# Window attention with expert rows on one core: the transposes of xn move ahead of the K projection on TensorE

### What is the reference?

```python
x = x + conv(_ln_c(x))            # x: (16, 128, 128, 128) f32
# conv: attention in windows of 4 x 4 tokens, 4 heads of 32 channels
qkv = xw @ w_qkv                  # 128 -> 3 * 128
attn = softmax(einsum('nqhd,nkhd->nhqk', q, k) * scale)
out = einsum('nhqk,nkhd->nqhd', attn, v) @ w_proj + b_proj
t = _to_tokens(x)                 # (16, 16384, 128)
t = t + ffn(_ln_t(t))             # logits = t' @ gate_w.T + gate_b, softmax over
                                  # tokens, top 8 per expert, experts, scatter-add
```

### What was edited?

In each step TensorE issues the four transposes of xn directly after the product with V, then K, then the four transposes of tn, then Q. Before, the order was K, transposes of xn, Q, transposes of tn. V and the output projection still follow. Each piece keeps its own waits.

```diff
@@ -662,12 +662,6 @@
                         ins.then_inc(pv_done, 1)
-                    if has(QKV):
-                        i = (u - QKV) % 2
-                        pe.wait_ge(xnT_ready, n - QKV + 1)
-                        after(pe, kT_ready, n - QKV)
-                        pe.matmul(ps_k[:, :], w_sb[:, C:2 * C], xnT[i][:, :], start=True, stop=True)\
-                          .then_inc(k_done, 1)
                     if has(XT):
                         pe.wait_ge(xn_ready, n - XT + 1)
                         after(pe, xnT_ready, n - XT)
@@ -679,9 +673,10 @@
                         ins.then_inc(x_turned, 1)
                     if has(QKV):
                         i = (u - QKV) % 2
-                        after(pe, qT_ready, n - QKV)
-                        pe.matmul(ps_q[:, :], w_sb[:, 0:C], xnT[i][:, :], start=True, stop=True)\
-                          .then_inc(q_done, 1)
+                        pe.wait_ge(xnT_ready, n - QKV + 1)
+                        after(pe, kT_ready, n - QKV)
+                        pe.matmul(ps_k[:, :], w_sb[:, C:2 * C], xnT[i][:, :], start=True, stop=True)\
+                          .then_inc(k_done, 1)
                     if has(TT):
                         pe.wait_ge(tn_ready, n - TT + 1)
                         after(pe, tnT_ready, n - TT)
@@ -689,6 +684,11 @@
                         ins.then_inc(t_turned, 1)
+                    if has(QKV):
+                        i = (u - QKV) % 2
+                        after(pe, qT_ready, n - QKV)
+                        pe.matmul(ps_q[:, :], w_sb[:, 0:C], xnT[i][:, :], start=True, stop=True)\
+                          .then_inc(q_done, 1)
```

### Where does the old version spend its time?

How to read it: one execution, slowest core, us unless ns; L and a number is a source line. 1 busy time by engine, 2 the same in 40 slices (tenths; PEclk the granted TensorE clock), 3 DMA queues, 4 the chain that set the end, 5 groups by cost and what they waited for, 6 DMA issues and landing times. The chain is left out here.

```text
span 3812.2 us, 153909 instructions
## 1 busy us (share of the span) xinstructions
PE 3651.2 (96%) x52814; PEld 2810.3 (74%) x52814; DVE 3370.2 (88%) x11799; ACT 3382.3 (89%) x7056; POOL 3058.3 (80%) x3753
## 2 busy tenths in 40 slices
PE   8999999999999999999999999999999999999671
PEld 5777777777777777777777777777777777777441
DVE  7888889988999889998899889998999988998771
ACT  7999999999999999999999999999999999999420
POOL 6888888888898888888888888888888888888516
PEclk9999999999999999999999999999999999999785
DMA  4555555555555555555555555555555555556561
GB/s 133 154 154 149 153 153 155 152 152 153 154 154 152 153 152 157 154 151 152 155 152 154 154 153 154 150 155 154 152 152 156 153 151 152 156 154 181 165 236 45
DMA packets 371966, 583.79 MB, mean 153 GB/s; under 512 B 89052, under 2 KB 90652, under 8 KB 371740
## 3 DMA queue, kind: packets, MB, share of 16 engines
q1 hardware_dynamic: 365648, 571.84, 52.8%
q0 software_dynamic: 4096, 8.32, 0.8%
q10 hardware_dynamic: 1996, 1.52, 0.1%
HBM read 173.05 MB, written 139.33 MB: 82 GB/s over the span
## 5 line engine op out<-in xcount | busy, mean ns | idle before, releaser
L567 POOL TENSOR_SCALAR tn<-arena_a,rstd,nmr 128x128 f32<-128x128 f32 x2048 | 890.9, 448 | 349.7 <-DVE nmr L885 342.1
L755 ACT ACTIVATE arena_b<-arena_d,nmr,rstd 128x128 f32<-128x128 f32 x2048 | 846.2, 491 | 78.3 <-DVE nmr L885 70.2
L591 POOL TENSOR_TENSOR rstd<-vareps,minus_half 128x8 f32<-128x8 f32 (+1 forms) x521 | 848.5, 1629 | 13.0 <-DVE vareps L916 13.0
L579 POOL TENSOR_TENSOR arena_a<-arena_d,bp_sb 128x512 f32<-128x512 f32 x512 | 654.0, 1277 | 66.3 <-POOL tn L567 6.5
L598 POOL TENSOR_TENSOR arena_c<-arena_c,rc 128x512 f32<-128x512 f32 x512 | 536.9, 1049 | 168.7 <-DVE rc L970 168.7
L862 DVE TENSOR_TENSOR arena_a<-bank,arena_a 128x512 f32<-128x512 f32 x512 | 350.0, 684 | 280.6 <-PE bank L703 278.9
L669 PE MATMUL bank<-arena_b,w_sb 128*128 128x512 f32 x1024 | 578.2, 647 | 1.1 <-ACT arena_b L774 1.1
L662 PE MATMUL bank<-arena_b,arena_c 128*32 128x128 f32 x16384 | 543.5, 273 | 9.4 <-DMA arena_b<-arena_c 9.2
L703 PE MATMUL bank<-wp_sb,oT 128*128 128x128 f32 x4096 | 542.3, 276 | 1.9 <-ACT oT L764 1.6
L648 PE MATMUL bank<-arena_a,arena_b 128*32 128x128 f32 x16384 | 541.8, 273 | 2.2 <-ACT bank L778 2.2
L696 PE MATMUL bank<-w_sb,arena_b 128*128 128x128 f32 x4096 | 541.3, 275 | 0.0
(11 more groups left out here) (138 smaller groups left out, 6765.8 us busy)
## 6 DMA issues: line engine op xcount, KB each, us to landing
arena_d<-in_x SPq DMA_DIRECT2D x512, 256.0 KB, 3.0
arena_a<-arena_b SPq DMA_DIRECT2D x2048, 64.0 KB
arena_b<-arena_c SPq DMA_DIRECT2D x2048, 64.0 KB, 2.0
out<-arena_a SPq DMA_DIRECT2D x512, 256.0 KB, 3.1
arena_a<-in_L_ffn_weight SPq DMA_DIRECT2D x40, 256.0 KB, 7.0
arena_b<-in_L_ffn_weight SPq DMA_DIRECT2D x40, 256.0 KB, 6.5
w1h<-in_L_ffn_weight SPq DMA_DIRECT2D x24, 256.0 KB, 4.6
w2h<-in_L_ffn_weight SPq DMA_DIRECT2D x24, 256.0 KB, 4.3
```

Source lines behind the costliest of these rows:

```text
L567: ins = pool.tensor_scalar(tn[k][:, C * j:C * j + C], t[:, C * j:C * j + C], rstd[i][:, 4 + j:5 + j], nmr[i][:, 4 + j:5 + j], ALU.mult, AL ...
L579: pool.tensor_tensor(b, xin[(u - XT) % 4].rearrange("p (j c) -> p j c", j=J), bp_sb[:, :].unsqueeze(1).to_broadcast([P, J, C]), ALU.add)\
L591: pool.tensor_tensor(rstd[i][:, lo:hi], vareps[i][:, lo:hi], minus_half[:, lo:hi], ALU.pow)\
L755: ins = nc.scalar.activation(xn[i][:, C * j:C * j + C], xin[(u - XN) % 4][:, C * j:C * j + C], ACT.Identity, bias=nmr[i][:, j:j + 1], scal ...
```

### What were the times without the change?

| | |
|---|---|
| time, median of 3 runs | 3814.16 us |
| profiled execution: time, span | 3814.09 us, 3812.2 us |
| TensorE (PE) busy | 3651.2 us, 96% |
| weight loads (PEld) busy | 2810.3 us, 74% |
| VectorE (DVE) busy | 3370.2 us, 88% |
| ScalarE (ACT) busy | 3382.3 us, 89% |
| GpSimd (POOL) busy | 3058.3 us, 80% |
| PE, ACT, DVE busy in 100 to 3500 us | 3393.78, 3210.74, 3117.59 us |
| granted TensorE clock, mean and in 100 to 3500 us | 0.979, 1.00 |

### What did the forecast say?

TensorE was taken as the bound. With the passage priced at zero and 17 us of waits taken as 13 us after partial absorption, 3814.16 us before became a forecast of 3,827 us, between 3,811 and 3,842.

### What happened to the run time?

Run time stayed within half a per cent, down by 0.38%.

The kernel after the change takes 3799.97 us (median of 5, 3798.2 to 3801.26) against 3814.16 us before: a ratio of 0.9962, with a 95% interval of 0.9948 to 0.9977. It is faster by 14.2 us, where the prediction had 13 us slower.

The account below looks back on a forecast made before the run.

Parts of the forecast that it names:

- the ring of work that each step repeats: TensorE's repeating work, about 6.9 us a step, claimed to keep it busy 3,394 of 3,400 us.
- a cheaper ring or new waits: The only two things claimed able to move the time: less TensorE work time per step, or added waiting inside it.
- the passage from 32-wide to 128-wide work: On TensorE, paid by K before and the first transpose after; change priced at zero, within 0.01 us a step.
- The rival forecast of 3804 us: Passage 0.02 us a step cheaper, waits absorbed: 10 us gained over 512 steps; faster by over 0.2% given 0.07.
- The added waits: In 28 of 64 chunks, those with pair work, TensorE loses 0.6 us each: 17 us, taken as 13.
- The reason given for the waits: Early transposes overwrite the bank ScalarE's late gate-logits copy reads; K still follows, so the next gate starts 0.45 us later.

### Why was the prediction wrong?

The kernel was forecast at 3827 us, 13 us slower, and became 14.2 us faster. The main cause: behind the 32-wide matmuls the first instruction on the full array costs TensorE extra time, and a transpose in that place costs half as much extra as a projection. The K projection in the lead cost 0.104 us a step more than in the middle of the streak, the transposes of xn in the lead cost 0.051 us more, so a quiet step fell from 6.893 to 6.844 us. Over 512 steps that is about 25 us. Longer steps elsewhere gave 11.5 us of it back (26.3 - 14.8 us above the quiet step), which leaves some 13 of the 14.2 us.

That the kind of the leading instruction decides is shown by the runs below. That its price is the part of its weight load that nothing hides is a reading of the traces: the first full-array load starts together with its matmul in either order, and a projection's load is 0.051 us longer than a transpose's (192 and 141 ns), near the 0.053 us between the two prices. No run changed the load alone.

- That TensorE bounds the ring of work that each step repeats, so that only a cheaper ring or new waits can move the time, was right: the gain per quiet step came through in full wherever no other engine was late.
- The failed step: the passage from 32-wide to 128-wide work was priced as equal for K and for a transpose, "zero, give or take 0.01 us a step". The rival forecast of 3804 us allowed a gain of 0.02 us. It was 0.048 us. The kernel before already held the rows: weight loads of 192 ns (V and the output projection) against 141 ns (transposes), and 647 ns for a K matmul in the lead against some 594 ns for the same Q matmul. Two matmuls of K make 0.10 us. Only a transpose's own price as leader was missing, and no row supported setting it equal to K's; the shorter load pointed to a lower one.
- The order of the instructions was isolated. With the transposes of xn moved ahead of K and nothing else changed, the kernel took 3802.88 us with quiet steps of 6.847 us; with only Q and the transposes of tn exchanged, 3816.58 us and 6.890 us (the kernel before took 3815.57 us beside them). With V in the lead, whose instructions are as short as the transposes', the quiet step stayed at 6.890 us and V's group grew by 0.105 us a step. With the transposes of tn in the lead, it was 6.845 us again.
- The added waits were predicted at 17 us, taken as 13: transposes that meet ScalarE's copy of the gate logits in a full bank and lose 0.6 us in each of 28 chunks with pair work. Longer steps came, 11.5 us in sum, and the wait for that copy rose from 3.0 us to 16.9 us. That the size was nearly right was luck, as the count was wrong. One step was taken for all chunks with pair work, but all of these waits lie in seven stretches of some 75 us, one for each of seven pairs of images. They are where VectorE works on the statistics of the pair's gathered rows: in the middle of one it was busy for 54.8 of 55 us before the change, and for 51.5 and 52.2 us in the stretches on either side, which have pair work too. The seven stretches grew by some 7.5 us in sum, over 1 us each, and the other 4 us came outside them. TensorE's waits for the moves of the probabilities by DMA, which were not predicted, rose from 1.1 to 6.7 us, 3.5 us of that in two waits in the first and last steps.
- The reason given for the waits was too narrow. With the transposes of tn in the lead the waits for that copy are gone, and the long steps held 27.6 us all the same, with waits for ScalarE's copy of the attention output, the moves of the probabilities, and others. In eight steps of such a stretch VectorE was busy for 56.68 of 56.90 us already before, and the same eight steps took 57.1 us after the change; there a shorter ring on TensorE cannot be collected.
- How much is VectorE's was tested by leaving out three quarters of its search for the largest logits. In the seven stretches the length above the quiet step went from some 13 us to nothing in the old order, and from some 20 to 5.4 us in the new one. The waits for the logits copy shrank from 16.9 to 4.6 us, and the gain of the order rose from 14.2 only to 16.5 us (3797.85 against 3781.39 us). So VectorE's backlog makes most of those waits, and not all of the lost gain. The rest, 7.0 us of length in long steps (11.7 - 4.7), shows as waits behind ScalarE's extra copies and for moves of the probabilities; how it splits was not isolated.

The Trainium skill, "TensorE: Matmul & The Clock Gate", in "Step-by-step: what each phase is for", says that the weights of the next tile load while the matmul of this one runs. The trace agrees inside a streak, where V's first load starts at 2206.16 and its first matmul at 2206.26, and not at the first load behind the 32-wide work, which starts with its matmul. The same page of the Trainium skill gives, under "LDWEIGHTS (loading the stationary operand)", a load as columns / 1.2 ns, an estimate of 107 ns for 128 columns. The records of single loads are longer and differ by kind, 192 ns for a projection and 141 ns for a transpose; there the measurement decides. "TensorEngine Tiling (Array Packing)", also of the Trainium skill, says under "Key Properties" that a change of tiling mode drains TensorE. The trace fits: in the new order the last 32-wide group took 0.99 us up to the first 128-wide instruction (2201.31 to 2202.30), where the group ahead of it, with as many equal instructions, took 0.87 us (2200.44 to 2201.31).

### What carries over to other kernels?

Where TensorE goes from narrow pieces back to the full array, try a transpose as the first instruction: here, in f32, a transpose led for 0.05 us and a projection for 0.10 us, with 512 columns or with 128. Compare the mean of a group in the lead with the mean of an equal group in the middle of a streak; the difference is what the place costs. Before taking a saving times all steps, look for stretches where another engine is busy for nearly the whole time, since there it is not collected, and removing one named wait brought out others here. Count such stretches over the whole run rather than take one step of a kind for all of its kind.

### What was not expected of the hardware?

An f32 projection pays about 0.10 us for leading whether it streams 512 columns twice (K, 0.104 us) or 128 columns eight times (V, 0.105 us), and a transpose half of that (0.051 us). The recorded durations of the loads differ by about the same amount as the two prices (192 and 141 ns). Why a transpose's load is shorter was not tried.
